# Attention scored twice: maxima from one product, exponentials straight from a transposed second one

## The chip, the cores and the metric

One Trainium2 chip, one core. The metric is device time in microseconds (us) of one execution; the median of three runs stands for the kernel.

## The reference, cut to what matters

x is 4 x 512 tokens (B, Q) of 128 values (D), the context 4 x 77 (KV). Two layers each do gated cross-attention with 16 heads of 8, then a gated mixture of experts with the best 2 of 8 (F = 512).

```
x = x + tanh(g_xattn[0]) * L0_xattn(layernorm(x), ctx)       # softmax(QK^T / sqrt(8)) V, Wo, bo
x = x + tanh(g_ffn[0])   * L0_ffn(layernorm(x))              # softmax router, top 2, w1 b1 gelu w2 b2
x = x + tanh(g_xattn[1]) * L1_xattn(layernorm(x), ctx, itok_q, itok_k, mask)
x = x + tanh(g_ffn[1])   * L1_ffn(layernorm(x))

# L1_xattn, the part in which it differs
dist = (query_pos[:, :, None] - key_pos[:, None, :]).astype(scores.dtype)
scores = scores + (-_slopes(NUM_HEADS)[None, :, None, None] * dist[:, None, :, :])
scores = jnp.where(mask[:, None, :, :] == 0, -jnp.inf, scores)
m = jnp.max(scores, axis=-1, keepdims=True)
e = jnp.exp(scores - m)
attn = e / (1.0 + jnp.sum(e, axis=-1, keepdims=True))
```

## The kernel before, in words

**Layout.** Tokens are cut into 16 tiles (t) of 128. The 16 heads form four groups (g) of four; the keys of a group lie side by side in `kaug` as 4 x 77 = 308 columns (GK). Queries stand in `qaug` in 96 rows, in three parts: the rounded query twice and what rounding lost once (`q_high` on ACT, `q_low` on DVE). In layer 1 the rows 96 to 127 carry positions. PSUM has eight banks of 512 columns: 0 to 3 hold scores, 4 and 5 the turned exponentials, 6 numerator and denominator, 7 is shared by output products, routing and query products.

**Attention of one tile.** PE's `scores` (L853, matmul L881) writes four products of 128x308, to which layer 1 adds a mask matmul. DVE's `soft` (L1184) takes maxima per head (L1192) and writes scores less maxima to SBUF (L1200). ACT takes exponentials of that (L722) into `Pr`, with a column of ones at its end. PE's `turn` (L889) transposes `Pr` in three pieces of 103 columns for each group (L899) into banks 4 and 5; ACT copies each bank to `PT` (L744). PE's `values` (L903, L916) multiplies them with values and with ones, 24 matmuls of 128 columns. DVE's `divide` takes a reciprocal (L1206) and a product (L1210), PE's `out_product` (L983) goes through Wo, DVE's `residual` (L1217) adds it to X times the gate. POOL adds the output bias to X ahead (`biased`).

**Routing.** Tiles go in units of 4, 4, 2, 2, 2, 2 (`UNITS`). Of each unit PE transposes X (`raw_turn`, L938), ACT copies (`raw_copy`), PE makes logits (L951), DVE chooses experts (`choose`, L1238), PE counts (`place`, L955), DVE ranks (`rank`, L1256). DVE's statistics and POOL's `finish_xm` give mean and scale; ACT's `apply` (L694) normalises the tile into `XR`. POOL sends each row to its place in `xd` in DRAM by an indirect DMA per tile and choice (`scatter_rows`, L532), 32 a layer. In layer 0 seven DMAs on ACT's queue (`clear_rows`) first fill all of `xd` with zeros, 8.8 MB, and the first scatter waits for them.

**Experts.** 39 slots of 128 rows each. SP's `slot_loads` (L394) reads the slots' offsets into registers (L402), then loads weights (L410) and rows (L417). PE turns rows (L1078), multiplies up (L1087) and down (L1097); DVE copies and adds biases; ACT's gelu is L779; POOL scatters results to `yd`. In layer 0 the mask of layer 1 is made in slot 4 (`masks`, L1377). At the end tokens are gathered, weighed and added.

**What sets the order.** Each engine has its program written out by hand; nothing is scheduled. PE in tile t issues scores of t+1, values of t-1, the output product of t-2, turns of t, then routing. SP is one queue: 12 DMAs spread each batch's queries over `qaug` (`spread_q`, L371), then key positions, W2 (L392), positions (L383), then `slot_loads`. POOL normalises the 12 later tiles (L264), then makes layer 1's key positions, its keys (L573) and its positions (L579 to L585), and dispatches. ACT spreads constants for layer 1 (L665). A semaphore count stands behind every hand-over, as here for the turn of exponentials:

```
for c in range(NC3):
    last = pe.transpose(bank(4 + m % 2)[0:CH, P * c:P * c + P],
                        Pr[:, t % 2, g, CH * c:CH * c + CH], ident)
last.then_inc(sem(f"pt_ps{l}"), 1)
```

## Time and profile before

| | |
|---|---|
| Median of 3 runs | 525.15 us (522.76 to 528.26) |
| Profiled execution | 531.75 us, span 529.9 us |
| PE busy | 383.1 us (72%), 3800 matmuls |
| PE weight loads (PEld) | 323.1 us (61%) |
| DVE busy | 357.4 us (67%), 1135 instructions |
| ACT busy | 213.1 us (40%), 399 instructions |
| POOL busy | 238.6 us (45%), 371 instructions |

The span is the time between the first and the last instruction on the profiler's record; the rest of the execution lies around it. All durations below are of this one execution, which is 6.6 us over the median. A busy PE is one that has matmuls in flight; PEld runs beside it. The granted clock (PEclk) is a share of 2.4 GHz. Shares over the whole span mix stages that have different limits, so the stretches of a single stage are what is to be read.

### The profile page before, as it was taken

What the parts mean: (1) busy time and instruction counts of PE and PEld (TensorE: products, weight loads), DVE (VectorE), ACT (ScalarE), POOL (GpSimd) and SP (SyncE); (2) the same over time, 40 slices, a digit from 0 to 9 for tenths busy, and PEclk for the clock granted to TensorE, in tenths of its full rate; (3) what the DMA queues carried; (4) which work ended last, traced back from release to release, by engine and by line L of the source; (5) the groups of instructions that cost most, each with busy time, mean ns of one, the idle gap of its engine ahead of it and who ended that gap; (6) DMA issues with size and microseconds to landing.
All of it is one profiled execution on the core that took longest, in us unless ns stands there. A gap on an engine that the chain in (4) does not pass through costs nothing.

```text
span 529.9 us, 12261 instructions
## 1 busy us (share of the span) xinstructions
PE 383.1 (72%) x3800; PEld 323.1 (61%) x3800; DVE 357.4 (67%) x1135; ACT 213.1 (40%) x399; POOL 238.6 (45%) x371
## 2 busy tenths in 40 slices
PE   4679929879720889999717988998882099989950
PEld 2257726666610889888604766676672088888850
DVE  3966988887481476666469968898838156566635
ACT  2668815546411222322143745564541123232313
POOL 3499960074775145444504602027277414444440
PEclk9977968897755789999957989998855589999995
DMA  6421834616114467677290203030011456767717
GB/s 190 65 40 32 294 111 179 220 44 210 37 36 139 124 182 218 198 226 203 86 309 9 52 11 80 8 91 27 16 36 36 142 145 203 208 191 234 214 54 220
DMA packets 61902, 67.83 MB, mean 128 GB/s; under 512 B 19387, under 2 KB 41936, under 8 KB 61552
## 3 DMA queue, kind: packets, MB, share of 16 engines
q1 hardware_dynamic: 52320, 48.82, 33.6%
q10 hardware_dynamic: 4976, 9.80, 5.1%
q0 software_dynamic: 4544, 8.44, 4.6%
q8 instruction: 33, 0.54, 0.4%
q14 instruction: 29, 0.24, 0.1%
HBM read 42.44 MB, written 19.37 MB: 117 GB/s over the span
## 4 chain that ended last, share of the span: by engine, by line
PE 29%; SPq 15%; DVE 13%; DMA 12%; issue 12%; POOL 11%; ACT 7%; POOLq 0%; ACTq 0%; DVEq 0%
POOL xd L532 8%; PE PS L1087 6%; SPq L402 6%; DMA arenaA<-in_w1b 5%; PE PS L899 5%; PE PS L916 4%; PE PS L1097 4%; SPq L371 3%; SPq L417 3%; PE PS L881 2%; SPq L410 2%; DMA arenaA<-yd 2%; DVE arenaB L1200 2%; DMA qaug<-arenaA 1%; DVE mx L1192 1%
## 5 line engine op out<-in xcount | busy, mean ns | idle before, releaser
L605 POOL DMA_INDIRECT yd<-arenaB,sidx x78 | 77.3, 991 | 113.2 <-DVE arenaB L1419 106.3
L779 ACT ACTIVATE arenaB<-arenaB 128x512 f32<-128x512 f32 x78 | 49.2, 630 | 144.0 <-DVE arenaB L1404 138.9
L532 POOL DMA_INDIRECT xd<-XR,dest x64 | 62.7, 980 | 85.8 <-ACT XR L694 38.0
L1087 PE MATMUL PS<-arenaB,arenaA 128*128 128x128 f32 x624 | 89.6, 289 | 11.0 <-DMA arenaA<-in_w1b 7.1
L1404 DVE TENSOR_TENSOR arenaB<-PS,arenaA 128x512 f32<-128x512 f32 x78 | 53.9, 691 | 54.9 <-PE PS L1087 54.9
L1087 PEld LDWEIGHTS PS<-arenaB,arenaA 128*128 128x128 f32 x624 | 80.8, 202 | 16.2 <-DVE arenaB L1397 11.0
L1097 PE MATMUL PS<-W,arenaB 128*128 x624 | 83.8, 278 | 0.3
L744 ACT ACTIVATE arenaA<-PS 103x384 f32<-103x384 f32 x128 | 57.1, 488 | 58.5 <-PE PS L899 56.7
L1097 PEld LDWEIGHTS PS<-W,arenaB 128*128 128x128 f32 x624 | 76.7, 194 | 1.0 <-issue 0.9
L899 PE MATMUL PS<-cst,arenaB 128*103 128x128 f32 x384 | 63.7, 308 | 10.7 <-ACT arenaB L722 5.6
L899 PEld LDWEIGHTS PS<-cst,arenaB 128*103 128x103 f32 x384 | 51.9, 190 | 20.5 <-issue 12.9
L1192 DVE TENSOR_REDUCE mx<-PS 128x8 f32<-128x616 f32 x64 | 48.3, 792 | 16.3 <-PE PS L884 8.1
L1078 PE MATMUL PS<-cst,arenaA 128*128 128x128 f32 x78 | 22.8, 292 | 42.3 <-DMA arenaA<-xd 42.3
L1200 DVE TENSOR_TENSOR arenaB<-PS,mx 128x616 f32<-128x616 f32 x64 | 47.8, 788 | 0.0
L881 PE MATMUL PS<-kaug,qaug 96*128 96x308 f32 (+1 forms) x128 | 39.6, 415 | 10.2 <-DVE arenaB L1200 4.6
L722 ACT ACTIVATE arenaB<-arenaB 128x616 f32<-128x616 f32 x64 | 42.4, 711 | 5.5 <-DVE arenaB L1200 5.4
L1206 DVE RECIPROCAL arenaB<-PS 128x128 f32<-128x128 f32 x32 | 30.4, 951 | 13.8 <-PE PS L916 13.5
L1397 DVE COPY arenaB<-PS 128x128 f32<-128x128 f32 x78 | 21.9, 281 | 24.9 <-PE PS L1078 24.3
L1078 PEld LDWEIGHTS PS<-cst,arenaA 128*128 128x128 f32 x78 | 11.8, 151 | 43.2 <-issue 41.8
L916 PE MATMUL PS<-arenaA,vbd 103*32 103x128 f32 x768 | 32.9, 314 | 1.8 <-DVE arenaB L1210 1.7
L881 PEld LDWEIGHTS PS<-kaug,qaug 96*128 96x128 f32 (+1 forms) x128 | 25.9, 226 | 13.5 <-DVE arenaB L1200 5.3
L916 PE MATMUL PS<-arenaA,cst 103*32 103x128 f32 x768 | 32.0, 307 | 0.0
(143 smaller groups left out, 557.0 us busy)
## 6 DMA issues: line engine op xcount, KB each, us to landing
arenaA<-in_w1b SPq DMA_DIRECT2D x78, 322.0 KB, 3.2
xd<-maskw ACTq DMA_DIRECT2D x6, 1290.0 KB, 5.5
arenaA<-xd SPq DMA_DIRECT2D x78, 64.5 KB, 2.7
qaug<-arenaA SPq DMA_DIRECT2D x72, 64.0 KB, 2.0
W<-in_w SPq DMA_DIRECT2D x2, 2048.0 KB, 9.2
arenaA<-yd SPq DMA_DIRECT2D x16, 256.0 KB, 4.7
yd<-arenaB,sidx POOLq DMA_INDIRECT x78, 3.7
xd<-maskw ACTq DMA_DIRECT2D x1, 1032.0 KB, 5.6
```

The lines of the kernel that those rows point to most:

```text
L532: pool.indirect_dma_start(xd, bass.IndirectOffsetOnAxis(ap=dest[:, t, k:k + 1], axis=0), XR[:, t, k, :], None).then_inc(sem(f"xd_in{l}"), 16)
L605: pool.indirect_dma_start(yd[l], bass.IndirectOffsetOnAxis(ap=sidx[:, s:s + 1], axis=0), Yb[:, s % 4, :], None, bounds_check=TOPK * B * Q - 1,
L744: act.activation(PT[:, t % 2, NC3 * g:NC3 * g + NC3, :], bank(4 + m % 2)[0:CH, 0:NC3 * P].rearrange("p (c q) -> p c q", c=NC3), ACT.Copy). ...
L779: act.activation(ge[:, s % 4, :], hb[:, s % 2, :], ACT.Gelu_apprx_tanh)\
L881: last = pe.matmul(bank(g)[:, 0:GK], qaug[0:K, b % 2, g, at:at + P], rhs, start=True, stop=(l == 0))
L899: last = pe.transpose(bank(4 + m % 2)[0:CH, P * c:P * c + P], Pr[:, t % 2, g, CH * c:CH * c + CH], ident)
L916: last = pe.matmul(bank(6)[32 * g:32 * g + 32, P * den:P * den + P], lhs, PT[:, t % 2, NC3 * g + c, :], start=(c == 0), stop=(c == NC3 - 1))
L1087: last = pe.matmul(bank(2 + s % 2)[:, P * n:P * n + P], WS[:, s % WRING, P * n:P * n + P], XT[:, s % 2, :], start=True, stop=True)
L1097: last = pe.matmul(bank(6 + s % 2)[:, 0:D], ge[:, s % 4, P * n:P * n + P], W2[:, bass.ds(at[s] + n * D, D)], start=(n == 0), stop=(n == FC ...
L1192: dve.tensor_reduce(m, s, AX.X, ALU.max).then_inc(sem("dve_chain"), 1)
L1200: dve.tensor_tensor(Dm[:, hf, :, :].rearrange("p g (j k) -> p g j k", j=JH), s, m.unsqueeze(3).to_broadcast([P, 2, JH, KV]), ALU.subtract)\
L1404: dve.tensor_tensor(hb[:, s % 2, :].rearrange("p (n q) -> p n q", n=FC), bank(2 + s % 2).rearrange("p (n q) -> p n q", n=FC), WS[:, s % WR ...
```

## The change

A unit is now two tiles, 256 tokens, everywhere; a layer has eight.

- **Scores for the maxima.** `scores` (four quarters a unit) is computed as before, but only DVE's maxima read it (`top_scores`). `halve` splits the 2 x 16 maxima of a token into a rounded part and the rest, PE turns them into rows 96 to 127 of a ring bank (`turn_maxima`), ACT copies them to `NM` (`maxima`).
- **Scores for the exponentials.** `flipped` scores again with keys as the stationary side: 103 keys in partitions, 256 tokens in columns. A second matmul, with `sel` as its stationary side, subtracts each key's head maximum (and adds the mask in layer 1). A bank holds two such blocks; a unit takes six fills, alternating between banks 4 and 5 with the turned maxima. ACT's `exponent` reads 103x512 from PSUM and writes `PTs` at once. The subtraction, the transposes and the copies are gone.
- **Values** are 256 columns wide, 24 matmuls a unit of two tiles.
- **Logits from the output product.** Wo is widened by eight columns, Wo times router (`wox`), and in layer 0 the bias goes in as a matmul of one row (`box`). What X itself adds comes from a matmul of `xnT` (`base`) and is scaled on DVE (`raw_logits`). `finish_tokens` does residual, logits, statistics and choice in one. `raw_turn`, `raw_copy`, `logits` and `biased` are gone. The inverse root starts from logarithm and exponential on ACT (`seed`), with one round of Newton instead of three.
- **No clearing.** `xd` isn't cleared. Each expert's region is 128 rows longer, and SP writes 128 rows of zeros behind each expert's last row, at offsets read from `ends`, ahead of the slots' weights, and waits for these before it loads rows; one small DMA clears the rows past all regions.
- **Moved work.** Layer 1's keys and constants go from POOL to ACT, in units 0 to 3 of layer 0. Layer 1's query positions go from POOL's attention stretch to expert slots of layer 0 (ACT in slots 8, 11, 17; DVE in 14, 20), through DRAM (`posd`). The mask is made in slots 23 to 31 instead of 4, now in two layouts. POOL rounds `sel` between the normalisation and the key positions. In layer 1 SP loads positions 0 and 1 at the head of its program for that layer.

The diff, cut to what the prediction speaks of:

```diff
-REGION = B * Q
-UNITS = ((0, 4), (4, 4), (8, 2), (10, 2), (12, 2), (14, 2))
...
+REGION = B * Q + P
+UNITS = B * Q // (2 * P)
...
+    c = np.zeros((P, G, NC3 * CH), np.float32)
+    for g in range(G):
+        for r in range(GK):
+            j, k = divmod(r, KV)
+            c[k, g, r] = 1.0
+            c[96 + G * g + j, g, r] = -1.0
+            c[112 + G * g + j, g, r] = -1.0
+    return c.reshape(P, G * NC3 * CH)
...
+                sp.wait_ge(sem("ends_ready"), l + 1)
+                for e in range(0, E, 4):
+                    at = nc.values_load_multi_w_load_instructions(
+                        ends[0:1, e:e + 4], engines=[mybir.EngineType.SP], min_val=0, max_val=E * REGION - P)[1]
+                    for i in range(4):
+                        sp.dma_start(xd[bass.ds(at[i], P), :], zeros[:, :]).then_inc(sem(f"pad_in{l}"), 16)
                 sp.wait_ge(sem("soff_ready"), l + 1)
...
+                        sp.wait_ge(sem("pos_ready"), 1)
+                        sp.dma_start(posd, posf).then_inc(sem("posd_in"), 16)
...
-                if l == 0 and u == 0:
-                    pool.wait_ge(sem("xd_clear"), 16 * ZPARTS)
...
+            pool.wait_ge(sem("sel_in"), 16)
+            pool.tensor_copy(sel[:, :, :].rearrange("p g c -> p (g c)"), selin).then_inc(sem("sel_ready"), 1)
...
-                    act.wait_ge(sem("zero_ready"), 1)
-                act.dma_start(xd_parts[:, ZPART * i:ZPART * i + n, :],
-                              zeros.unsqueeze(1).to_broadcast([P, n, 4 * ROW])).then_inc(sem("xd_clear"), 16)
...
+            def maxima(l, u):
+                act.wait_ge(sem("n_ps"), UNITS * l + u + 1)
+                act.activation(NM[96:128, W2Q * u:W2Q * u + W2Q], bank(4 + FILLS * u % 2)[96:128, 0:W2Q], ACT.Copy)\
+                   .then_inc(sem("ring"), 1)
...
+            def exponent(l, u, k):
+                act.wait_ge(sem("t_ps"), 2 * NC3 * UNITS * l + 2 * NC3 * u + k + 1)
+                if k == 0 and u >= 2:
+                    act.wait_ge(sem("o_ps"), UNITS * l + u - 1)
+                act.activation(PTs[u % 2][:, 2 * k:2 * k + 2, :],
+                               bank(4 + (FILLS * u + 1 + k) % 2)[0:CH, 0:2 * W2Q].rearrange("p (m q) -> p m q", m=2),
+                               ACT.Exp).then_inc(sem("ring"), 1)
+            def seed(l, u):
+                act.wait_ge(sem("var_ready"), UNITS * l + u + 1)
+                y, var = rstd[:, 0, 2 * u:2 * u + 2], rstd[:, 1, 2 * u:2 * u + 2]
+                act.activation(y, var, ACT.Ln, scale=-2.0).then_inc(sem("log_ready"), 1)
+                act.wait_ge(sem("log_ready"), UNITS * l + u + 1)
...
+                    if l == 0 and u < G:
+                        if u == 0:
+                            act.wait_ge(sem("kl_ready"), 2)
+                        k_heads(act, 1, u).then_inc(sem("kaug_ready1"), 1)
+                        key_constants(u)
+                    if u >= 2:
+                        apply(l, u - 2)
+                    if u + 1 < UNITS:
+                        maxima(l, u + 1)
+                    if u in (1, 3):
+                        xnT_copy(l, (u + 3) // 2)
             def routing(l):
-                apply(l, NU - 3)
-                raw_copy(l, NU - 2)
-                raw_copy(l, NU - 1)
-                apply(l, NU - 2)
...
-                    if t == 0 and g == 0:
-                        pe.wait_ge(sem(f"pad_ready{l}"), 1)
-                    if m >= 2:
-                        pe.wait_ge(sem(f"pt_ready{l}"), m - 1)
...
+                for i in range(2):
+                    last = pe.matmul(bank(4 + FILLS * u % 2)[96:128, P * i:P * i + P],
+                                     HL[:, i, :, :].rearrange("p a h -> p (a h)").bitcast(F32), ident,
+                                     start=True, stop=True)
+                last.then_inc(sem("n_ps"), 1)
...
+                    pe.wait_ge(sem("ring"), FILLS * UNITS * l + f - 1)
+                if k == 0:
+                    pe.wait_ge(sem("ring"), FILLS * UNITS * l + FILLS * u + 1)
+                    if u == 0:
+                        pe.wait_ge(sem("sel_ready"), 1)
+                        pe.wait_ge(sem("kpad_ready"), 1)
+                K, low = (P, 0) if l else (96, 96)
+                at = W2Q * (u % 2)
+                for i in range(2):
+                    g = 2 * (k % 2) + i
+                    to = bank(4 + f % 2)[0:CH, W2Q * i:W2Q * i + W2Q]
+                    pe.matmul(to, kaug[0:K, l, B * g + b, CH * c:CH * c + CH], qaug[0:K, b % 2, g, at:at + W2Q],
+                              start=True, stop=False)
+                    last = pe.matmul(to, sel[low:P, g, CH * c:CH * c + CH], NM[low:P, W2Q * u:W2Q * u + W2Q],
+                                     start=False, stop=True)
...
+                        pe.wait_ge(sem(f"vbd_in{l}"), 16 * 6)
+                    else:
+                        pe.wait_ge(sem("ot_ready"), UNITS * l + u)
+                for den in range(2):
                     for g in range(G):
                         at = C_BD + (l * NC3 + c) * 32
                         lhs = cst[0:CH, at:at + 32] if den else vbd[:, l, c, G * b + g, :]
-                        last = pe.matmul(bank(6)[32 * g:32 * g + 32, P * den:P * den + P], lhs,
...
+                    to = bank(7)[:, YW * i:YW * i + YW]
+                    last = pe.matmul(to, OT[:, u % 2, P * i:P * i + P], wox[:, l, :], start=True, stop=(l == 1))
+                    if l == 0:
+                        last = pe.matmul(to, one[0:1, :], box[0:1, :], start=False, stop=True)
+                last.then_inc(sem("y_ps"), 1)
...
+                for quarter in range(4):
+                    scores(l, 0, quarter)
+                turn_maxima(l, 0)
+                for u in range(UNITS):
+                    more = u + 1 < UNITS
+                    if u in (2, 4):
+                        q_product(l, u // 2 + 1)
+                    flipped(l, u, 0)
+                    flipped(l, u, 1)
+                    if u == 0:
                         xn_turn(l, 1)
-                    elif q_plan(t):
-                        q_product(l, q_plan(t))
-                    if t == NT - 1:
-                        turn(l, t, 0)
-                        turn(l, t, 1)
-                    if t >= 1:
-                        values(l, t - 1, 0)
-                    if t >= 2 and not q_plan(t):
-                        out_product(l, t - 2)
-                    if l == 0 and t == 0:
-                        pe.wait_ge(sem("kl_ready"), 2)
-                    if l and t == 0:
-                        pe.wait_ge(sem("qlo_ready1"), 2)
-                    if t < NT - 1:
-                        turn(l, t, 0)
-                    if t >= 1:
-                        values(l, t - 1, 1)
-                    if t < NT - 1:
-                        turn(l, t, 1)
-                    if t == 0:
+                    if more:
+                        scores(l, u + 1, 0)
+                    flipped(l, u, 2)
+                    if l == 0 and u == 0:
+                        centre_router()
+                    if u >= 2:
+                        place(l, u - 2)
+                    if more:
+                        scores(l, u + 1, 1)
+                    flipped(l, u, 3)
+                    values(l, u, 0)
...
-                for hf, (s, m, count) in enumerate(ready):
-                    dve.wait_ge(sem("dve_chain"), count)
-                    if t >= 1:
-                        dve.wait_ge(sem(f"exp{l}"), 2 * t + hf - 1)
-                    dve.tensor_tensor(Dm[:, hf, :, :].rearrange("p g (j k) -> p g j k", j=JH), s,
-                                      m.unsqueeze(3).to_broadcast([P, 2, JH, KV]), ALU.subtract)\
...
+            def halve(l, u):
+                dve.wait_ge(sem("max"), 4 * UNITS * l + 4 * u + 4)
+                if u:
+                    dve.wait_ge(sem("n_ps"), UNITS * l + u)
+                link(dve.tensor_copy(HL[:, :, 0, :], mx[:, :, :]))
+                dve.tensor_tensor(HL[:, :, 1, :], mx[:, :, :], HL[:, :, 0, :].bitcast(F32), ALU.subtract)\
+                   .then_inc(sem("hl"), 1)
...
+                dve.wait_ge(sem("y_ps"), UNITS * l + u + 1)
+                y = bank(7)[:, 0:n * YW].rearrange("p (i y) -> p i y", i=n)
+                xs = X[:, t0:t0 + n, :]
+                moved = mark(dve.scalar_tensor_tensor(out=xs, in0=y[:, :, 0:D], scalar=tg[:, l:l + 1], in1=xs,
+                                                      op0=ALU.mult, op1=ALU.add))
+                dve.wait_ge(sem("base_read"), B * l + u // 2 + 1)
+                dve.scalar_tensor_tensor(out=L[:, t0:t0 + n, :], in0=y[:, :, D:YW], scalar=tg[:, l:l + 1],
+                                         in1=LA[:, t0:t0 + n, :], op0=ALU.mult, op1=ALU.add).then_inc(sem("lg_read"), 1)
+                seen(moved)
...
+                    if l == 0 and s in MASK_SLOTS:
+                        masks(MASK_SLOTS.index(s))
+                    if l == 0 and s in POS_TURNS:
+                        positions(POS_TURNS.index(s))
```

PE's queue at the pace of layer 0, before: what tile 5 issues, from its neighbour's scores to the logits (`kaug` against `qaug` are scores, `arenaA` with `vbd` or `cst` values and denominators, `cst` with `arenaB` transposes of exponentials).

```order
L881 MATMUL PS<-kaug,qaug 128x308 x4
L916 MATMUL PS<-arenaA,vbd 32x128 x12
L983 MATMUL PS<-aw,arenaB 128x128
L899 MATMUL PS<-cst,arenaB 103x128 x6
L916 MATMUL PS<-arenaA,cst 32x128 x12
L899 MATMUL PS<-cst,arenaB 103x128 x6
L938 MATMUL PS<-cst,X 128x128 x4
```

The same queue in the new kernel, in the middle of unit 2 of layer 0: fills 3 and 4, the first of three value steps, and the output product of the unit before.

```order
L921 MATMUL PS<-qaug,kaug 103x256
L923 MATMUL PS<-NM,sel 103x256
L921 MATMUL PS<-qaug,kaug 103x256
L923 MATMUL PS<-NM,sel 103x256
L940 MATMUL PS<-arenaA,vbd 32x256 x4
L940 MATMUL PS<-arenaA,cst 32x256 x4
L1007 MATMUL PS<-wox,arenaB 128x136
L1009 MATMUL PS<-box,one 128x136
L1007 MATMUL PS<-wox,arenaB 128x136
L1009 MATMUL PS<-box,one 128x136
L882 MATMUL PS<-kaug,qaug 128x308 x2
```

The transposes are gone; in their place stand pairs of key and selector matmuls, of which a unit has twelve, with scores, values and output products between fills.

DVE's queue in layer 0, before: two maxima, two subtractions, the residual of an older tile and the division of the one after it, then the routing of a unit.

```order
L1192 TENSOR_REDUCE mx<-PS 128x8 x2
L1200 TENSOR_TENSOR arenaB<-PS,mx 128x616 x2
L1217 SCALAR_TENSOR_TENSOR X<-PS,tg,X 128x128
L1206 RECIPROCAL arenaB<-PS 128x128
L1210 TENSOR_TENSOR arenaB<-PS,arenaB 128x128
```

Now, for one unit of two tiles, from the division of the unit before to the token work:

```order
L1230 RECIPROCAL arenaB<-PS 128x256
L1233 TENSOR_TENSOR arenaB<-PS,arenaB 128x256
L1216 TENSOR_REDUCE mx<-PS 128x8 x2
L1297 TENSOR_TENSOR misc<-PS,chosen 128x32
L1300 TENSOR_REDUCE misc<-chosen 128x8
L1306 TENSOR_REDUCE dest<-misc 128x4
L1309 TENSOR_TENSOR before<-before,misc 128x8
L1216 TENSOR_REDUCE mx<-PS 128x8 x2
L1223 CAST HL<-mx 128x2x16
L1224 TENSOR_TENSOR HL<-mx,HL 128x2x16
L1251 SCALAR_TENSOR_TENSOR X<-PS,tg,X 128x256
```

The subtractions have left; the splitting of the maxima (L1223, L1224) has come, and the residual is one instruction for two tiles.

SP's queue at the tail of layer 0, before: W2, positions, then the slots' offsets and weights.

```order
L392 DMA W<-in_w 128x4096
L383 DMA qaug<-pos 32x4x512 x2
L402 TENSOR_LOAD soff
L402 ISA x8
L410 REGISTER_ALU
L410 DMA arenaA<-in_w1b 128x644
```

Now; the block from `ends` to its four DMAs stands there twice.

```order
L393 DMA W<-in_w 128x4096
L399 TENSOR_LOAD ends
L399 ISA x8
L402 ISA
L402 DMA xd<-zeros 128x129
L402 ISA
L402 DMA xd<-zeros 128x129
...
L409 TENSOR_LOAD soff
L409 ISA x8
L417 REGISTER_ALU
L417 DMA arenaA<-in_w1b 128x644
```

Eight register values and eight DMAs of zeros have moved in ahead of the first weights; the two position DMAs have left.

## Rows read from the trace of the kernel before

**Rows 1.** Stretches: us, busy PE, PEld, DVE, ACT, POOL; PEclk, DMA, GB/s.

```profile
24.00:144.00 120.00, 91.99 (x1133) 72.61 (x1133) 91.72 (x216) 69.37 (x137) 73.78 (x101) 0.82 0.42 129
144.00:174.00 30.00, 5.65 (x45) 4.31 (x38) 14.74 (x77) 4.87 (x9) 18.35 (x30) 0.50 0.26 86
174.00:262.00 88.00, 81.97 (x662) 78.90 (x662) 57.59 (x200) 24.58 (x39) 37.37 (x38) 0.95 0.64 184
...
286.00:396.00 110.00, 96.11 (x1192) 73.62 (x1191) 86.59 (x237) 59.53 (x119) 41.65 (x101) 0.87 0.16 38
396.00:424.00 28.00, 5.26 (x45) 4.13 (x37) 14.95 (x76) 4.54 (x8) 16.88 (x29) 0.50 0.28 87
```

**Rows 2.** Timeline of PE: start, us, what, count [idle before <- releaser].

```profile
75.94 1.09 PE L832 MATMUL PS<-cst,XR 128*128 128x128 f32 x4 [8.87 <-DVE X L1217]
...
110.90 0.82 PE L881 MATMUL PS<-kaug,qaug 96*128 96x308 f32 x4
111.65 0.86 PE L916 MATMUL PS<-arenaA,vbd 103*32 103x128 f32 x24
112.44 0.49 PE L983 MATMUL PS<-aw,arenaB 128*128 128x128 f32 x2
112.77 0.82 PE L899 MATMUL PS<-cst,arenaB 128*103 128x128 f32 x6
113.52 0.86 PE L916 MATMUL PS<-arenaA,cst 103*32 103x128 f32 x24
...
118.98 1.38 PE L881 MATMUL PS<-kaug,qaug 96*128 96x308 f32 x4
120.28 1.51 PE L916 MATMUL PS<-arenaA,vbd 103*32 103x128 f32 x24
...
192.66 1.30 PE L1087 MATMUL PS<-arenaB,arenaA 128*128 128x128 f32 x8 [2.04 <-DVE arenaB L1397]
...
306.34 0.62 PE L881 MATMUL PS<-kaug,qaug 128*128 128x308 f32 x1 [2.05 <-DMA qaug<-arenaA]
```

**Rows 3.** Timeline of DVE, same columns.

```profile
147.02 0.35 DVE L1217 SCALAR_TENSOR_TENSOR X<-PS,tg,X 128x128 f32<-128x128 f32 x1 [0.56 <-PE PS L983]
...
149.77 0.17 DVE L1242 COPY misc<-PS 128x16 f32<-128x16 f32 x1
...
318.82 1.50 DVE L1192 TENSOR_REDUCE mx<-PS 128x8 f32<-128x616 f32 x2
...
321.66 0.34 DVE L1217 SCALAR_TENSOR_TENSOR X<-PS,tg,X 128x128 f32<-128x128 f32 x1
322.10 0.96 DVE L1206 RECIPROCAL arenaB<-PS 128x128 f32<-128x128 f32 x1
```

**Rows 4.** Chain that ended last, at both tails; SPq is SyncE's sequencer.

```profile
167.24 2.29 DMA xd<-XR,dest
...
424.16 0.87 SPq L402
...
426.24 0.33 SPq L410
426.76 0.74 SPq L410
```

**Rows 5.** Groups of instructions, shapes apart: busy, mean ns | idle before <- releaser.

```profile
L532 POOL DMA_INDIRECT xd<-XR,dest x64 | 62.7, 980 | 85.8 <-ACT XR L694 38.0 <-DMA xd<-maskw 28.7 <-issue 17.1
L744 ACT ACTIVATE arenaA<-PS 103x384 f32<-103x384 f32 x128 | 57.1, 488 | 58.5 <-PE PS L899 56.7
L573 POOL TENSOR_SCALAR kaug<-W,cst 96x1232 fp32r<-96x1232 f32 x4 | 13.6, 3407 | 0.4
L665 ACT ACTIVATE kaug<-cst 32x308 fp32r<-32x308 f32 x16 | 6.0, 444 | 0.1
L280 ACT ACTIVATE kaug<-W,cst 96x1232 fp32r<-96x1232 f32 x2 | 2.6, 1324 | 0.2 <-DVE W L1167 0.2
```

**Rows 6.** Timeline of POOL: the normalisation of the later tiles.

```profile
24.14 10.43 POOL L264 TENSOR_SCALAR XR<-X,misc 128x128 f32<-128x128 f32 x12
```

More of the change, by code:

```diff
@@ new lines, in attention @@
+                top_scores(l, 0, 0)
+                top_scores(l, 0, 1)
+                halve(l, 0)
+                nothing_before(l)
+                for u in range(UNITS):
+                    more = u + 1 < UNITS
+                    if u:
+                        divide(l, u - 1)
+                    if u in (2, 4):
+                        q_low(l, u // 2 + 1)
+                    if more:
+                        top_scores(l, u + 1, 0)
+                    if u == 0:
+                        q_low(l, 1)
+                    if u >= 2:
+                        rank(l, u - 2)
+                    if more:
+                        top_scores(l, u + 1, 1)
+                        halve(l, u + 1)
+                    if u:
+                        finish_tokens(l, u - 1)
+                    if l and u == 0:
+                        norm_x(1, 2, B - 2, False)
+                    if u in (0, 2, 4, 5):
+                        raw_logits(l, (0, None, 1, None, 2, 3)[u])
@@ new lines, in positions @@
+            def positions(step):
+                if step == 0:
+                    dve.wait_ge(sem("pos_parts"), 2)
+                    dve.tensor_tensor(posf, posf, posh.bitcast(F32), ALU.subtract).then_inc(sem("pos_low"), 1)
+                else:
+                    dve.wait_ge(sem("pos_parts"), 3)
+                    dve.scalar_tensor_tensor(out=posf.bitcast(F32R), in0=posf, scalar=cst[96:128, C_QA + 1:C_QA + 2],
+                                             in1=posh.bitcast(F32), op0=ALU.mult, op1=ALU.add)\
+                       .then_inc(sem("pos_ready"), 1)
```

747 lines of the change are left out of this document (352 added, 395 removed).

## The prediction

> **What bounds the kernel now.** I read the table of stretches first [rows 1]: attention of layer 0 (24 to 144), its routing tail (144 to 174), its experts (174 to 262), then layer 1 in the same order. The reader is to see that in both attention stretches PE and DVE are both near full (92.0 and 91.7 of 120 us; 96.1 and 86.6 of 110), with a granted clock of 0.82 and 0.87; that in both tails (30 and 28 us) no compute engine works much; and that the experts are PE alone (82.0 of 88). The change rewrites the first two kinds of stretch, so it is judged there.
>
> The PE timeline gives the pace inside attention [rows 2]. At 2.4 GHz four scores take 0.75 us (110.90 to 111.65), twelve value matmuls 0.79 (to 112.44), an output product 0.33, six transposes 0.75 (112.77 to 113.52). At 1.2 GHz the same scores take 1.30 (118.98 to 120.28), so the lower level costs some 1.75 times. In the DVE timeline [rows 3] two maxima (L1192) take 1.5 us, a reciprocal 0.96, and the run from an updated X to routed logits and statistics 2.75 (147.02 to 149.77). Between the end of the maxima and the residual at 321.66 lie the two subtractions, 1.4 us a tile. PE stood 8.9 us ahead of 75.94 for a residual of DVE, in a stretch where POOL worked on the positions of layer 1 [rows 2]. Last the chain at the tails [rows 4]: the last scatter lands in 2.3 us, then SP loads registers and rows. Scatters take 0.98 us each and 0.3 of issue between, and in layer 0 they had waited 28.7 us for the clearing of xd [rows 5].
>
> **The change, part by part.** A unit is now two tiles (8 units a layer), so before it costs 120/8 = 15.0 us in layer 0 and 110/8 = 13.8 in layer 1.
>
> PE, one unit at 2.4 GHz. It loses 24 transposes (4 x 0.75 = 3.0) and keeps 8 scores (1.5). It gains the second scoring: six fills of four matmuls of 256 columns, two of keys and two of the selector, 24 in all. No row shows that shape: below lies a 128-column transpose (0.125 us), above a 308-column score (0.19). I take 0.16, nearer the score, so 3.85; ends 3.0 and 4.5. Values move the same columns in half as many, wider matmuls: 2.9 (between 2.4 and the 3.16 of now). Output products with logit columns and the bias row 1.0, turned maxima and place matmuls 0.55, the share of query products, turns and base logits 1.1. Sum 10.9. Before it is about 10.0 by the same rows. Layer 1 adds the mask matmuls, which stay, and loses the bias row: 11.4. So PE gets more work, not less.
>
> DVE, one unit: four maxima 3.0, a reciprocal of twice the width 1.8 (twice 0.96 less its fixed part), a product 0.4, splitting the maxima 0.4, ranks 0.7, the finishing of tokens 2.7, query low parts and base logits 0.5: 9.5. It was 3.0 + 2.8 (subtractions) + 1.9 + 0.6 + 0.7 + about 3.5 of routing and statistics = 12.5. This is what the change buys: DVE falls below PE. ACT: six exponentials of 103x512 from PSUM at about 0.6 replace four exponentials and eight copies (0.49 for 384 columns [rows 5]), so 6 us against 7 and more.
>
> Pace: PE's 10.9 binds. At each unit's head the first fill waits for maxima turned by PE and copied by ACT, with only a turn or base logits behind it: 0.3 us on the mean. So 11.3 in layer 0 and 11.7 in layer 1, the last unit 1.6 less as it scores nothing ahead.
>
> Extras of layer 0. (a) The selector table is rounded by POOL behind the normalisation of 12 tiles, which ends at 34.6 [rows 6]. L573 takes 3.4 us for this width with a multiplication [rows 5]; a plain copy lies between nothing and that, and I take the middle, 1.8: the first fill starts at 36.4. (b) ACT makes the layer 1 keys (1.3 [rows 5]) and constants (four at some 0.4, 1.5 [rows 5]) between the last exponential and the maxima copy of units 0 to 3: units 0 and 1 last 11.5 before other waits, and units 2 and 3, with the row scaling there too, 12.6. (c) Unit 1 waits for the spread queries: 12 DMAs need about 10 us, as the 2.05 us wait ahead of 306.34 shows [rows 2], where they had 8; in the new order PE reaches them 7 us after the query's low part: 2.9 us. (d) Unit 0 has the small router products between ACT and PE: 1.5. Units: 13.0 + 14.4 + 12.6 + 12.6 + 3 x 11.3 + 9.7 = 96. (e) PE stands from 28.6 to 36.4 and again in unit 1, and long stands were followed by slow work in this trace (the four turns at 75.94 take 1.09 us, the scores at 118.98 1.30 [rows 2]): I put 2 to 3 us on each, 6 with one more for units 2 and 3. So attention ends at 36.4 + 96 + 6 = 138.5, against 144: -5.5. The 8.9 us stall is in the 15.0 per unit that goes.
>
> Tail. After the last value matmul: divide 2.5, output 0.9 at the low clock, finish 2.7, place 0.5, own scale and rank 2.0, with hand-overs 9.5 us. POOL would have only 8 scatters left (10 us against 20 today). But SP now first loads 8 register values and issues 8 zero DMAs before the weights. By [rows 4] four values need 2.1 us (424.16 to 426.24) and a DMA 0.52 (426.24 to 426.76): 8 us for the zeros, 4 for four weights, 4 until the first rows have landed. SP, not POOL, is now last: 9.5 + 16 = 25.5 us, against 29.5 and 28. So -4 and -2.5. What is queued behind SP's wait for the ends is all weight loads of the layer; PE waits for them.
>
> Layer 1 attention: scores to first fill 5, then 12.5 + 14.5 + 5 x 11.7 + 10 = 95.5, and 2.5 of low clock behind the query wait: 103 against 110. -7.
>
> Experts of layer 0: the lump of mask work at slot 4 (PE stood 2.0 us ahead of 192.66 [rows 2] and then ran slower) is spread over slots 23 to 31: -4. The two position steps on DVE (2.1 each, against a slack of about 1.4 in that loop) and the mask table's load add 2. Net -2. Not clearing xd costs nothing on the path after that, since it only held POOL. Positions of batch 0 are loaded behind the 2 MB of weights, and should land before 285; if not, up to 3.
>
> Sum: -5.5 - 4 - 2 - 7 - 2.5 = -21. The profiled execution took 531.75 (span 529.9), 6.6 over the median of 525.15; applied to the median, 504.
>
> **The rivals.** *More gain.* The fills go at 0.12 and PE stays at 2.4 GHz: 1.0 us less a unit, until DVE with its hand-overs (10.4) binds: 16 x 0.7 = 11, and half of the 8.5 us of low clock, 4: 489. For it: the granted clock of layer 1 was 0.87 with PE 87% busy [rows 1]. Against: every score row is at 0.19. The Trainium skill (TensorE: Matmul & The Clock Gate, Part 3) says a weight load overlaps a running matmul only where their row groups differ. In layer 0 keys use rows 0 to 95 and the selector 96 to 127, in layer 1 both use all; no row here shows such a pair. By it layer 0 alone would gain 24 x 0.04 = 1.0 us a unit, some 496 in all.
>
> *Gain eaten.* The two PSUM banks of the ring (4 and 5) hold fill and exponential in lock step: a fill (0.64) and its exponential (0.6) with two hand-overs need 0.8 per fill at the least, but where PE reaches the next fill early it waits. With 1.3 us lost a unit, 21 in all: 525. For it: transposes already waited for L744's copies (and by [rows 5] ACT, on the other side, stood 56.7 us for those transposes). Against: there is 0.4 to 1.9 us of other PE work between fills.
>
> *Slower: the clock.* If those short stands in every unit make PE fall to 1.2 GHz, a unit costs 10.9 x 1.75 = 19 instead of 10.9. Each unit at the lower level costs 8 us; the gain is gone from 3 of 16, and beyond that it is slower; with 5 units more than I count, 504 + 40 = 544. For it: clocks of 0.82 and 0.87 today with denser DVE-bound work, and PE's work grows by a tenth, so this kernel leans on the clock more. Against: from 110.90 to 113.52 PE held 2.4 GHz while it stood less than 0.1 us between groups [rows 2]. The Trainium skill (the same page, A second HAM failure mode: psum-queue depth-cycling) tells of a kernel whose short stands between groups that cycle through PSUM banks made the clock swing; by it this rival happens, at the time just given. The trace so far bears it out only for longer stands, so it keeps the smaller chance.
>
> **How the numbers follow.** Forecast (494 to 514) 0.50, more gain 0.15, eaten 0.17, clock 0.18. Predicted 504. The range reaches into both outer cases, as fills have ends 14 us up and down and the clock may cost one to four units: 486 to 530. Under 1% (5 us) a measurement of this kernel cannot tell a change from none. Faster by over 1%: forecast, more gain and the fast edge of eaten, 0.70; within 1%: 0.13; slower: 0.17.
>
> **What would show it.** Right: fills at about 0.16 us a matmul; units 11 to 12 us apart; PE's first fill at 36 to 37; DVE under 85% in attention; in both tails SP, not POOL, ahead of the first row load, some 25 us after the last value matmul; no 9 us stall near 66. Wrong: a clock in attention under 0.8; fills over 0.2; DVE as the last wait of most output products; first scores of layer 1 waiting for positions.

## The result and the profile after

The changed kernel takes 598.84 us (median of 4, 595.26 to 605.21) against 526.03 for the one before: a ratio of 1.137, interval 1.126 to 1.148. The forecast was 504, with a range to 530. It lies 69 us over the range's end. A ratio is estimated from the executions in the faster of two states, so it differs a little from the quotient of the medians.

The profiled execution's span is 593.3 us, against 529.9. I cut both spans at the same events: the first score, the last value matmul and the first turned rows of each layer's experts.

| stage, us | before | forecast | after |
|---|---|---|---|
| start to last value matmul of layer 0 | 143.8 | 138.5 | 224.1 |
| tail of layer 0 | 29.7 | 25.5 | 25.9 |
| experts and combination of layer 0, to the first score of layer 1 | 111.2 | 109 | 112.2 |
| attention of layer 1 | 111.1 | 103 | 103.3 |
| tail of layer 1 | 28.3 | 25.5 | 25.3 |
| rest | 105.7 | 105.7 | 102.5 |

The stage in which the kernel lost is attention of layer 0: 80 us over the kernel before, of which the other stages gave 17 back. The others came out within 3.2 us of their forecasts. The table of stretches of the changed kernel answers to [rows 1] (columns: us, busy PE, PEld, DVE, ACT, POOL; PEclk, DMA, GB/s):

```profile
39.00:224.00 185.00, 182.67 (x812) 103.23 (x816) 57.85 (x189) 54.46 (x110) 30.59 (x61) 0.55 0.11 32
224.00:250.00 26.00, 4.43 (x30) 2.52 (x22) 12.15 (x54) 4.18 (x8) 12.33 (x18) 0.50 0.36 110
250.00:339.00 89.00, 81.74 (x663) 78.36 (x663) 63.31 (x203) 31.65 (x43) 39.72 (x37) 0.96 0.65 193
362.00:465.00 103.00, 89.98 (x844) 66.04 (x848) 64.74 (x217) 41.35 (x86) 40.76 (x88) 0.93 0.16 42
465.00:491.00 26.00, 2.45 (x39) 1.49 (x29) 12.33 (x55) 5.05 (x12) 12.96 (x18) 0.58 0.35 108
```

The first and the fourth line hold the same 192 fill matmuls, in layer 0 and in layer 1. In layer 0 PE has work for 182.7 of 185 us at a granted clock of 0.55; in layer 1 for 90.0 of 103 at 0.93. DVE has become light in both, as the change meant it to: 57.9 us in layer 0, which is the work of seven units (28 maxima, 7 reciprocals), so 8.3 a unit where I had 9.5. So PE alone binds in layer 0, and two things make it slow. The PE timeline shows both (it answers to [rows 2]; columns: start, us, what, rows*columns of the stationary operand). First layer 0 while the clock was 2.4 GHz, and then at 1.2:

```profile
137.32 0.37 PE L921 MATMUL PS<-qaug,kaug 96*103 96x256 f32 x1
137.62 0.36 PE L923 MATMUL PS<-NM,sel 32*103 32x256 f32 x1
137.91 0.36 PE L921 MATMUL PS<-qaug,kaug 96*103 96x256 f32 x1
...
144.51 0.82 PE L1007 MATMUL PS<-wox,arenaB 128*128 128x136 f32 x2
145.26 0.81 PE L1009 MATMUL PS<-box,one 1*128 1x136 f32 x2
146.01 0.82 PE L1007 MATMUL PS<-wox,arenaB 128*128 128x136 f32 x2
146.76 0.82 PE L1009 MATMUL PS<-box,one 1*128 1x136 f32 x2
...
149.00 0.54 PE L921 MATMUL PS<-qaug,kaug 96*103 96x256 f32 x1
149.47 0.53 PE L923 MATMUL PS<-NM,sel 32*103 32x256 f32 x1
149.94 0.88 PE L882 MATMUL PS<-kaug,qaug 96*128 96x308 f32 x2
```

Layer 1, first at 1.2 GHz and then at 2.4:

```profile
369.61 0.41 PE L923 MATMUL PS<-NM,sel 128*103 128x256 f32 x1
369.82 0.41 PE L921 MATMUL PS<-qaug,kaug 128*103 128x256 f32 x1
...
382.44 0.28 PE L923 MATMUL PS<-NM,sel 128*103 128x256 f32 x1
382.55 0.28 PE L921 MATMUL PS<-qaug,kaug 128*103 128x256 f32 x1
382.67 0.28 PE L923 MATMUL PS<-NM,sel 128*103 128x256 f32 x1
...
387.18 0.62 PE L882 MATMUL PS<-kaug,qaug 128*128 128x308 f32 x1 [3.99 <-DMA qaug<-arenaA]
```

The distance between starts is what a matmul costs. It is 0.12 us in layer 1 and 0.29 in layer 0, at the same clock and for the same 256 columns. At 1.2 GHz it is 0.21 (369.61 to 369.82) and 0.47 (149.00 to 149.47). The difference in form is in the rows: layer 1 uses rows 0 to 127 for both matmuls; layer 0 alternates between rows 0 to 95 and rows 96 to 127.

PEld's timeline shows what the added time is. In layer 0 a weight load begins when its own matmul begins in the timeline above (137.62, 137.91): the matmul before had its own load from 137.32 and 0.12 us of columns behind that, so it was through by 137.61, and nothing runs beside the load at 137.62. In layer 1 the loads for the matmuls at 382.55 and 382.67 begin 0.11 us ahead of them, while the matmul before is running.

```profile
137.62 0.16 PEld L923 LDWEIGHTS PS<-NM,sel 32*103 32x103 f32 x1
137.91 0.17 PEld L921 LDWEIGHTS PS<-qaug,kaug 96*103 96x103 f32 x1
```

```profile
382.44 0.17 PEld L921 LDWEIGHTS PS<-qaug,kaug 128*103 128x103 f32 x1
382.56 0.17 PEld L923 LDWEIGHTS PS<-NM,sel 128*103 128x103 f32 x1
```

0.29 us is thus the 0.12 of the columns and the 0.17 of an exposed load. What makes the load wait isn't shown. A unit of layer 0 at 1.2 GHz is then 24 x 0.47 = 11.3 for the fills, 5.1 for values, 3.0 for output products and 2.7 for scores: 22 of the 23 us (185/8) that it took, at the lower clock.

**The theories.** A: matmuls on sets of rows of unlike height don't overlap the next weight load with the running matmul, and work so exposed keeps the granted clock at 1.2 GHz. B: the stand ahead of the first fill dropped the clock, and fills cost what they cost. C: something else that only layer 0 has. Later D: a PE without pauses is throttled whatever it does.

### The profile page after: what moved, and what is told of

Read it like the earlier page. It is cut to its first block, busy times and chain, and to the rows that moved or that the text cites. A ratio compares the mean times of both kernels' runs of the same rounds, so it can differ in the third digit from the quotient of the medians.

```text
span 593.3 us, 10549 instructions
## 1 busy us (share of the span) xinstructions
PE 465.7 (78%) x3114; PEld 343.6 (58%) x3114; DVE 305.6 (52%) x1056; ACT 186.9 (31%) x347; POOL 194.9 (33%) x303
## 4 chain that ended last, share of the span: by engine, by line
PE 56%; SPq 16%; DMA 8%; issue 8%; DVE 7%; ACT 2%; POOL 1%; POOLq 0%; DVEq 0%; ACTq 0%
PE PS L940 11%; PE PS L923 9%; PE PS L921 8%; SPq L409 6%; PE PS L1102 6%; PE PS L882 5%; PE PS L1112 4%; PE PS L1007 3%; DMA arenaA<-in_w1b 3%; SPq L417 3%; SPq L424 3%; DMA X<-in_x 3%; PE PS L1009 2%; PE PS L900 2%; PE PS L969 2%
## 5 line engine op out<-in xcount | busy, mean ns | idle before, releaser
L921 PE MATMUL PS<-qaug,kaug 96*103 96x256 f32 (+1 forms) x192 | 76.5, 410 | 8.7 <-issue 6.9
L923 PE MATMUL PS<-NM,sel 32*103 32x256 f32 (+1 forms) x192 | 74.4, 399 | 0.0
L882 PE MATMUL PS<-kaug,qaug 96*128 96x308 f32 (+1 forms) x128 | 49.7, 471 | 14.5 <-DVE qaug L1200 5.0
L662 ACT ACTIVATE arenaB<-PS 103x512 f32<-103x512 f32 x48 | 28.4, 596 | 89.0 <-PE PS L923 89.0
L921 PEld LDWEIGHTS PS<-qaug,kaug 96*103 96x103 f32 (+1 forms) x192 | 41.1, 214 | 23.3 <-issue 18.4
L923 PEld LDWEIGHTS PS<-NM,sel 32*103 32x103 f32 (+1 forms) x192 | 39.3, 205 | 23.0 <-issue 21.2
L662 ACT ACTIVATE arenaA<-PS 103x512 f32<-103x512 f32 x48 | 28.6, 596 | 72.1 <-PE PS L923 71.8
L882 PEld LDWEIGHTS PS<-kaug,qaug 96*128 96x128 f32 (+1 forms) x128 | 29.4, 258 | 22.5 <-issue 9.7
L261 POOL TENSOR_TENSOR misc<-misc 128x2 f32<-128x2 f32 (+3 forms) x23 | 4.6, 201 | 114.2 <-ACT misc L672 61.4
L1230 DVE RECIPROCAL arenaB<-PS 128x256 f32<-128x256 f32 x16 | 28.0, 1751 | 13.4 <-PE PS L940 13.4
```

Of the source, the lines that this page charges most:

```text
L662: act.activation(PTs[u % 2][:, 2 * k:2 * k + 2, :], bank(4 + (FILLS * u + 1 + k) % 2)[0:CH, 0:2 * W2Q].rearrange("p (m q) -> p m q", m=2), ...
L882: last = pe.matmul(bank(g)[:, 0:GK], qaug[0:K, b % 2, g, at:at + P], kaug[0:K, l, B * g + b, 0:GK], start=True, stop=(l == 0))
L921: pe.matmul(to, kaug[0:K, l, B * g + b, CH * c:CH * c + CH], qaug[0:K, b % 2, g, at:at + W2Q], start=True, stop=False)
L923: last = pe.matmul(to, sel[low:P, g, CH * c:CH * c + CH], NM[low:P, W2Q * u:W2Q * u + W2Q], start=False, stop=True)
```

## Experiments: which rows

All are edits of the changed kernel. Times of single runs stand beside 523 to 527 us of the kernel before on the same chips. "Attention 0" is the stretch from the first fill to the last value matmul of layer 0, 185.1 us in the changed kernel; the clock is the profile's over that stretch.

**All 128 rows.**

```diff
-                K, low = (P, 0) if l else (96, 96)
+                K, low = (P, 0) if l else (128, 0)
```

with rows 96 to 127 of keys and queries and rows 0 to 95 of `NM` set to zero at the start, on POOL.

> Edit: in layer 0 the key matmul and the selector matmul of every fill use all 128 rows (added rows hold zeros), as in layer 1; three memsets on POOL before 24 us make them. Theory A (row sets): the pair alternates between rows 0 to 95 and 96 to 127, and a matmul then waits for its weight load, 0.47 us at 1.2 GHz and 0.29 at 2.4; on one set of rows it costs 0.21 and 0.12 as in layer 1. At 1.2 GHz throughout that takes 24 x 0.25 = 6 us off each of 8 units, some 550 us; with the clock back at 2.4 for most of it the unit is near layer 1's 12.5 us and the whole is 515 to 530. Theory B (the stand before the first fill or the output products with their one-row matmuls hold the clock low, fills cost what they cost): no more than 1% faster than the changed kernel, fills stay at 0.47.

Measured: 519.83 us (median of 4), ratio 0.986 to the kernel before (0.976 to 0.996). Attention 0 fell to 102.3 us at a clock of 0.92, and fills go at 0.12 us at 2.4 GHz. The second half of theory B, that fills cost what they cost, falls. PE still stood 4.9 us ahead of the first fill, so the stand alone doesn't hold the clock down. The rows of 24 matmuls a unit were worth 79 us.

**Only the selector's rows** (`(96, 0)` in the line above).

> Edit: only the selector matmul of layer 0 uses rows 0 to 127 (the added ones hold zeros), keys stay on rows 0 to 95. Theory A in its form 'both must use the same rows': fills stay at 0.47 at 1.2 GHz, no gain. Theory A in its form 'both must share a row from which they start': 0.21, as with all rows, some 520 to 550. Theory B: no change.

Measured: 518.25 us, attention 0 104.8 us at 0.87. The PE timeline:

```profile
93.58 0.28 PE L927 MATMUL PS<-NM,sel 128*103 128x256 f32 x1
93.71 0.28 PE L925 MATMUL PS<-qaug,kaug 96*103 96x256 f32 x1
93.83 0.28 PE L927 MATMUL PS<-NM,sel 128*103 128x256 f32 x1
```

So 96 and 128 rows go together at 0.12. The form of theory A "both must use the same rows" was wrong.

**Only the keys' rows** (`(128, 96)`).

> Edit: only the key matmul of layer 0 uses all 128 rows, the selector stays on rows 96 to 127. Theory A: one of the two loads, the one onto the wider set, is still not hidden, or both: 0.34 to 0.47 at 1.2 GHz, 570 to 600 us. Theory B: no change.

Measured: 593.19 us, attention 0 175 us at 0.59, and again 0.29 at 2.4 GHz:

```profile
130.93 0.36 PE L929 MATMUL PS<-NM,sel 32*103 32x256 f32 x1
131.22 0.36 PE L927 MATMUL PS<-qaug,kaug 128*103 128x256 f32 x1
131.51 0.36 PE L929 MATMUL PS<-NM,sel 32*103 32x256 f32 x1
```

**Rows 64 to 127 for the selector** (`(96, 64)`, with rows 64 to 95 of `NM` zero).

> Edit on the changed kernel: the selector matmul of layer 0 takes rows 64 to 127 (rows 64 to 95 of the maxima hold zeros), keys stay on 0 to 95. It tells a start away from row 0 (then 0.29 and 0.47 us a matmul stay, about 595 us) from a set of only 32 rows (then 0.12 and 0.21, about 518 us).

Measured: 603.62 us; at 2.4 GHz still 0.29:

```profile
135.24 0.36 PE L925 MATMUL PS<-qaug,kaug 96*103 96x256 f32 x1
135.53 0.36 PE L927 MATMUL PS<-NM,sel 64*103 64x256 f32 x1
```

This leaves two readings: a set that doesn't begin at row 0 costs, or one lower than some height between 64 and 96 does. The next run has a short set that begins at row 0.

**The bias matmul with 128 rows instead of one.**

```diff
-                        last = pe.matmul(to, one[0:1, :], box[0:1, :], start=False, stop=True)
+                        last = pe.matmul(to, one[:, :], box[:, :], start=False, stop=True)
```

> Edit on e2_sel_rows (518.3 us): the bias matmul of layer 0's output product has 128 rows (all but one of ones and bias hold zeros) instead of one. At 2.4 GHz the four matmuls L1007 and L1009 of a unit take 1.70 us in e2_sel_rows. Theory A taken further (any change between sets of rows of another size exposes loads): down to 1.3, as layer 1's two take 0.66; 3 us in all, 515. Theory 'only sets that don't begin at row 0 cost': a row at 0 costs nothing extra, 1.70 stays, 518.

Measured: 508.88 us. Four matmuls of an output product:

```profile
87.02 0.50 PE L1015 MATMUL PS<-wox,arenaB 128*128 128x136 f32 x2
87.36 0.40 PE L1017 MATMUL PS<-box,one 128*128 128x136 f32 x2
87.59 0.40 PE L1015 MATMUL PS<-wox,arenaB 128*128 128x136 f32 x2
87.82 0.39 PE L1017 MATMUL PS<-box,one 128*128 128x136 f32 x2
87.96 0.53 PE L890 MATMUL PS<-kaug,qaug 96*128 96x308 f32 x2
```

From 87.02 to 87.96 is 0.94 us. With one row, in the kernel of e2_sel_rows, it was 1.71:

```profile
91.37 0.50 PE L1011 MATMUL PS<-wox,arenaB 128*128 128x136 f32 x2
91.80 0.49 PE L1013 MATMUL PS<-box,one 1*128 1x136 f32 x2
92.23 0.50 PE L1011 MATMUL PS<-wox,arenaB 128*128 128x136 f32 x2
92.66 0.49 PE L1013 MATMUL PS<-box,one 1*128 1x136 f32 x2
93.08 0.55 PE L886 MATMUL PS<-kaug,qaug 96*128 96x308 f32 x2
```

A one-row set that begins at row 0 costs as well, so for it the height is enough. For sets of 32 and 64 rows height and start aren't told apart: none that begins at row 0 was run. I had expected 1.3 for the four matmuls and 3 us in all; it was more. The gain of 9 us rests on single runs; over four runs the same kernel took 512.11 (506.99 to 515.38), 6 us under the single run of e2_sel_rows.

**Both key matmuls of a fill, then both selectors**, the sets as in the changed kernel.

> Edit on the changed kernel (598.8 us): a fill issues both key matmuls, then both selector matmuls, so there are two changes of row set a fill instead of four; the work is the same. If a change between sets costs, only every other matmul takes 0.47 at 1.2 GHz, the others 0.21 to 0.28, and the time is near e9_half: 550 to 570 us. If each matmul on rows 96 to 127 costs by itself, selectors stay at 0.47 each: 590 us and over.

Measured: 579.85 us, attention 0 159.0 us at 0.55. At 2.4 GHz each pair of a kind takes 0.41 us:

```profile
125.89 0.48 PE L926 MATMUL PS<-NM,sel 32*103 32x256 f32 x2
126.30 0.48 PE L921 MATMUL PS<-qaug,kaug 96*103 96x256 f32 x2
126.71 0.48 PE L926 MATMUL PS<-NM,sel 32*103 32x256 f32 x2
127.12 0.55 PE L882 MATMUL PS<-kaug,qaug 96*128 96x308 f32 x2
```

That is 0.29 + 0.12: one of each two pays, the one at the change, with 32-row and with 96-row matmuls alike. It is the change from one set to the other that costs, not the short matmul. Attention 0 fell by 26 us, which is what 12 loads less a unit cost at 1.2 GHz (12 x 0.26 x 8 = 25). The clock stayed at 0.55, so the whole gained less than I expected; the next section comes back to that.

Keys as three sets of 32 rows beside the selector's fourth, which would tell sets of one height at other places, wasn't tried.

## Experiments: the clock

The exposed loads of layer 0's 192 fill matmuls, at 2.4 GHz, are 192 x (0.29 - 0.12) = 33 us. The selector's rows were worth 80 us of attention 0. The other 47 go with the clock: 0.55 in attention 0 against 0.87 with the selector repaired.

**No stand before the first fill**: POOL rounds the selector table ahead of the 12 tiles.

> Edit: POOL rounds the selector table before it normalises the 12 tiles, so PE no longer stands 6.9 us before the first fill at 39.0. Theory A: the first fill comes 5 to 6 us earlier, the clock of the layer 0 units stays between 0.5 and 0.6 as fills still cost 0.47, 593 us. Theory B in its form 'the stand dropped the clock and it never recovered': clock near 0.8 and over, units of 15 us, some 540 us.

Measured: 592.2 us. First fill at 35.6 instead of 39.0, clock 0.56. The first half of theory B falls too: the stand doesn't explain the clock.

**Half of the junctions** (on e2_sel_rows).

```diff
+                    low = 96 if l == 0 and i else 0
```

> Edit on e2_sel_rows (518.3 us): of every two selector matmuls of a fill in layer 0 the second is on rows 96 to 127 again, so half of the junctions are between two sets of rows. If the loss is the exposed loads alone: 12 x 0.17 = 2 us a unit, 535 us, with the clock as in e2_sel_rows (0.86 in 36 to 140). If the exposed loads also cost the clock: half of the way to the changed kernel or more, 555 to 590 us, clock in attention of layer 0 under 0.75.

Measured: 558.41 us, attention 0 144.2 us at 0.63. 39 us more than e2_sel_rows for half of the junctions, against 17 by the loads alone.

Beside e13_grouped this run says something that theory A doesn't foresee. Both have two changes of set a fill and so the same exposed loads, and both keep the one-row bias. The clock was 0.55 in e13_grouped and 0.63 here, and attention 0 took 159.0 and 144.2 us. They differ in the short matmuls: all selectors there, every second one here. So the number of exposed loads doesn't by itself set the clock.

**Layer 1 split the same way** (on e2_sel_rows). Its exponentials miss the positions and the mask.

> Edit on e2_sel_rows (518.3 us): the other way round, layer 1's second scoring takes keys on rows 0 to 95 and the selector on rows 96 to 127, as layer 0 had it in the changed kernel. It leaves the positions and the mask out of layer 1's exponentials, so the output is another. Theory A (a selector on rows 96 to 127 exposes both weight loads of a pair, and PE so slowed is granted 1.2 GHz): layer 1's pairs take 0.29 and 0.47 us a matmul, its attention stretch grows from 103 to 170 or more, 580 to 600 us. If the exposed loads cost only their own time at 2.4 GHz, 24 x 0.17 x 8 = 33 us: 551. Theory C (it was something of layer 0: one-row matmuls, keys made in the same stretch): no change, 518.

Measured: 561.99 us. Attention of layer 1 went from 104.2 to 150.0 us, pairs at 0.29 and 0.47. The 46 us are 33 of loads and 13 of clock, which fell from 0.93 to 0.76 over the stretch. For the price of a matmul theory C falls: layer 1 pays the same. For the clock a part of it stands, since I had expected 170 or more, and the clock fell less than in layer 0.

**The bias alone repaired**, the selector still on rows 96 to 127.

> Edit on the changed kernel (598.8 us): the bias matmul has 128 rows instead of one; the selector stays on rows 96 to 127. In e6_box_rows the four matmuls of an output product fell from 1.70 to 0.94 us at 2.4 GHz and the whole from 518.3 to 508.9. Theory A with the clock as its second part (each junction between sets of unlike height exposes loads, and the share of such work sets the clock): more than the 8 x 1.4 = 11 us that the four matmuls lose at 1.2 GHz, since layer 1 split the same way but without one-row matmuls held 0.77: clock in attention of layer 0 from 0.57 to 0.65 or more, 550 to 580 us. Rival (the clock has nothing to do with the one-row matmuls): 588.

Measured: 568.32 us, attention 0 160.7 us at 0.64. It gave 30 us, 24 of them in attention 0. The four matmuls of a unit took 1.8 us (116.08 to 117.90, mostly at 1.2 GHz) where they had taken 3.0, 9 us in all. So the one-row matmuls are a part of what layer 0 had over the split layer 1, and more than half of what they cost is clock. They aren't all of it: without them layer 0 is at 0.64, the split layer 1 at 0.76. What makes up the rest is open.

**Key matmuls issued three times** (on e2_sel_rows), all on rows 0 up.

> Edit on e2_sel_rows (518.3 us, clock in attention of layer 0 0.83): every key matmul of layer 0's second scoring is issued three times on the same operands, the first two overwritten, all on rows 0 up. That adds 24 full-height matmuls a unit, 24 x 0.11 = 2.7 us at 2.4 GHz, and leaves PE few pauses. Theory A (exposed loads lower the clock, being busy doesn't): clock 0.85 or more, 22 us more, 540. Rival D (a PE without pauses is throttled, whatever it does, as the changed kernel's was at 20.0 busy of 20): clock near 0.6, 580 us and over.

Measured: 536.87 us. Attention 0 of e2_sel_rows, and the first 110 of the 122 us that it took in e17_thrice, to be read beside the changed kernel's line above:

```profile
39.00:143.00 104.00, 94.57 (x804) 69.50 (x808) 57.09 (x189) 52.30 (x107) 29.57 (x60) 0.87 0.19 57
```

```profile
40.00:150.00 110.00, 101.99 (x893) 82.11 (x894) 52.66 (x167) 48.81 (x97) 24.71 (x50) 0.92 0.18 52
```

With more full-height work in it PE is busy for 102.0 of 110 us, a little more than in e2_sel_rows (94.6 of 104), and its clock is higher, 0.92. Two shorter stretches in which PE had no pause at all settle it, the first of e17_thrice, the second of the changed kernel:

```profile
120.00:130.00 10.00, 10.00 (x112) 8.51 (x114) 7.44 (x28) 5.03 (x11) 5.15 (x10) 1.00 0.14 39
```

```profile
60.00:80.00 20.00, 20.00 (x71) 12.02 (x66) 5.42 (x8) 3.36 (x6) 0.00 (x0) 0.50 0.06 15
```

Theory D falls. What the chip counts isn't shown. What is shown is that PE full of matmuls in unlike sets was held at 1.2 GHz for most of layer 0, and PE full of work whose fills are all full-height, with overlapping loads, was not. The second isn't a guarantee: from 90 to 100 us e17_thrice was without a pause too, at 0.57. That the exposed loads are the reason for the low clock is argued and not shown, and e13_grouped beside e9_half speaks against their number alone.

## Experiments: the best version

**Every matmul of the attention of layer 0 on 128 rows, the table rounded early.**

> Edit: the changed kernel with every matmul of layer 0's attention on all 128 rows (keys, selector, scores, bias) and the selector table rounded ahead of the normalisation. From e6_box_rows (508.9): the first fill 3 to 4 us earlier, 64 scores at 0.13 instead of 0.19 at 2.4 GHz, 3.8 us: 501 to 505 us. If scores on 96 rows cost nothing extra next to 128 (the 0.19 is something else): 505 to 508.

Measured: 510.89 us (508.75 to 513.01), ratio 0.966 (0.958 to 0.973).

**The zeros on ACT's queue** (on e10_best).

> Edit on e10_best: the eight register values and eight DMAs of zeros of each tail go from SP's queue to ACT's, behind ACT's last normalised tile. If SP's queue is what ends both tails, they shrink from the arrival of the slots' offsets on, 148.9 instead of 152.5 in e6_box_rows: 3.6 us each, 494 to 498 us. If the last scatters or ACT's zeros land later than SP's weights: under 1.5 us each, 500 us.

Measured: 515.45 us (512.34 to 516.14), no gain. The tail of layer 0 grew from 26.0 to 28.7 us. The chain that ended last shows more. In e10_best POOL's last scatter, not SP, already released what followed, so SP's queue was no longer the limit. Now that scatter took 7.2 us to land instead of 3.7; why wasn't looked into.

```profile
153.29 3.70 DMA xd<-XR,dest
157.07 0.87 SPq L409
```

```profile
151.22 7.17 DMA xd<-XR,dest
158.47 0.88 SPq L403
```

**Scores and keys on 96 rows, selector and bias on 128**, with the table rounded early and late:

> Edit on e6_box_rows (508.9): the selector table is rounded ahead of the normalisation; scores and keys of layer 0 stay on 96 rows. By e4_no_stand the first fill comes 3 to 4 us earlier: 505 to 509. If its place in POOL's queue delays the first normalised tiles by as much: as e16_box_timed.

> The kernel of e6_box_rows again, timed in rounds: 507 to 512. If 96-row scores beside 128-row fills cost as e10_best supposed (0.06 us each), it is 2 to 4 us slower than e10_best's 510.9; the single run of 508.9 says they do not.

Measured: 508.27 us (506.31 to 510.10) with a ratio of 0.968 (0.962 to 0.975), and 512.11 (506.99 to 515.38) with 0.969 (0.961 to 0.977). These two and e10_best can't be told apart; I'd keep e15_box_early_sel, the simplest of the early ones. Widening the scores gave nothing that can be measured. So the change does gain, 3.1% with nothing else changed and 3.2% with the table rounded early, once its short sets are gone.

## Why the prediction was wrong, point by point

**The step that failed** is the price of a fill matmul: "I take 0.16, nearer the score, so 3.85; ends 3.0 and 4.5". In layer 1 it was 0.12, at the lower end. In layer 0 it was 0.29 at 2.4 GHz, 7.0 us a unit, beyond the upper end, and 0.47 at 1.2 GHz, 11.3 us a unit, which is what most units paid. I had bounded the streaming of columns by the nearest rows of a timeline in which only full-height sets followed one another, and hadn't asked what a pair of unlike sets does to the weight load. The upper end should have been a matmul with its load beside it: the 0.12 and some 0.17, the size of a weight load of that shape in the profile after (L921's have a median of 180 ns).

**The clock** was a rival, "slower", with 0.18 and 544 us. Its price of the lower level, 19 us a unit, was near: a unit took 23, of which 24 x 0.26 = 6 were exposed loads. Its mechanism was not. I tied it to short stands between fills, and PE stood 2.3 us of 185. I allowed one to four units; nearly all of layer 0's were hit. The two effects add up on the same matmuls, and no case of mine had both. So the range ended 69 us too low. Both signs that I had named, a clock under 0.8 and fills over 0.2, were there. That the short sets brought the clock down is shown by their repair (0.55 to 0.87); through what they do so stays open.

**The rules I weighed.** The Trainium skill (TensorE: Matmul & The Clock Gate, Part 3) has a weight load pulled ahead where its row groups don't conflict. By it I named 496, a gain from the split rows. The runs disagree on both sides. On rows 0 to 95 and 96 to 127, which share none, each load was exposed (0.29 against 0.12), and full-height pairs, which share all their rows, overlapped. The latter would fit the page's other case, a load into the background buffer; no run here shows where a load goes. The same page's section on depth-cycling ties a swinging clock to short stands between groups; here the clock was lowest, 0.55, where PE stood for 2.3 of 185 us.

**What held.** Tails: 25.9 and 25.3 us for 25.5 each. SP was last in both, as forecast; the chain in layer 0's tail runs through L399 and L402 from 233.8 on:

```profile
233.78 0.50 SPq L399
...
240.59 0.33 SPq L402
240.98 1.04 SPq L409
...
247.33 2.58 DMA arenaA<-xd
```

The 8.9 us stall is gone.

**What came near by luck, and what missed.** Attention of layer 1 took 103.3 for 103, by errors that cancel. Fills at 2.4 GHz were 1 us a unit cheaper. Against that the first fill came 6.6 us behind the first score where I had 5, the wait for spread queries was 4.0 us (the row at 387.18) where the sum had 2.8 (14.5 - 11.7) besides the 2.5 of low clock behind it, and PE stood 2.6 us ahead of 413.59, which the sum didn't have. The first fill of layer 0 came at 39.0 for 36.4. The copy took 1.2 for 1.8, but the normalisation ended at 37.7 and not at 34.6: DVE had stood 4.5 us, to 19.4, for the later tiles of X, as it hadn't before. POOL's normalisation began at 27.2 instead of 24.1, and at 27.2 and 28.0 in e4_no_stand and e16_box_timed too. DVE per unit was 8.3 for 9.5. The experts' stage took 112.2 for 109: the 2.0 us stand at slot 4 went, but PE now stood 2.3 us ahead of 266.74 for weights. With the two short sets repaired, attention 0 takes 100.1 us in e16_box_timed, against my 96 + 6, and the kernel 512 against my 504. Since its fills cost 8 us less than my sum has for them, other terms of layer 0 were some 6 us too low: the rest of the sum came near, and not term by term.

## What to carry to other kernels

Before splitting the rows of the array between two operands, look at what follows what on PE: a change from a full-height set (96 to 128 rows here) to one of 1, 32 or 64 cost 0.17 to 0.19 us at each change at 2.4 GHz, and the clock stayed low on top. Fewer changes aren't enough: with half of them (e13_grouped) the clock was as low as with all. Padding the short operand with zero rows cost nothing measurable and won 80 us. And in a forecast, price a matmul in a new neighbourhood from start to start, with its weight load exposed as the upper bound.

## What the runs showed of the hardware

- Start to start, 256 columns, 103 stationary columns: 0.12 us at 2.4 GHz and 0.21 at 1.2 on 96/128 rows; 0.29 at 2.4 GHz where 32 or 64 rows alternate with 96 or 128, and 0.47 at 1.2 for 32 beside 96.
- In layer 0's unlike pairs a weight load (0.17 us at 2.4 GHz) began only when the columns of the matmul before had passed; in layer 1's full-height pairs it began 0.11 us ahead of its own matmul.
- A one-row bias matmul between full ones made an output product of two tiles 1.71 us instead of 0.94, at 2.4 GHz.
- Granted clock over attention 0: 0.87 with no short selector, 0.63 with half of the selectors short, 0.55 with all, also where the pairs are grouped and half of the changes gone; 0.64 with all short but no one-row matmul; 0.92 with more full-height work. PE without a pause was at 0.50 in 60 to 80 us of the changed kernel and at 1.00 in 120 to 130 us of e17_thrice.
